# A graph layer with a routed expert layer: one more group of statistics lead and another first chunk in block 0, a later norm, an earlier combine

## The diff under test

Four edits. In block 0, the statistics of group c + 6 instead of c + 5 follow the scalars of group c + 4 on VectorE. At the start, ScalarE splits chunk 0 before the third group is normalised, VectorE interleaves the two halves' subtraction with `zl`, and TensorE puts the third group's transpose between the halves of chunk 0; `zl` is computed ahead of `u`, with a semaphore of its own for `u`. In later blocks `ln_scalars`, `block_norm` and `row_scalars` are each written one chunk later. In the stage of the pairs, `combine` of the pair before stands first in its step instead of after `with_bias`.

```diff
 # ScalarE, start of block 0
             turned_copy(0)
             start_apply(1)
-            start_apply(2)
+            split_hi(0, 0)
             z_hi(0)
             turned_copy(1)
-            split_hi(0, 0)
+            start_apply(2)
             start_apply(3)
 # ScalarE, later blocks
-                if c == 8:
+                if c == 9:
                     block_norm(q, s)
 # VectorE, z_lo: zl first, then u
-                if g == 0:
-                    dve.wait_ge(gb_in, 16)
...
                 nc.vector.tensor_tensor(zl[:, sl]..., ALU.subtract).then_inc(zl_done, 1)
+                if g == 0:
+                    dve.wait_ge(gb_in, 16)
+                nc.vector.tensor_tensor(u[:, sl]..., ALU.add).then_inc(u_done, 1)
 # VectorE, block 0
             ln_scalars(2, 0)
+            split_lo(0, 0, [0])
             z_lo(0)
+            split_lo(0, 0, [1])
+            start_stats(4)
+            ln_scalars(3, 1)
+            start_stats(5)
             for c in range(NC):
-                if c == 0:
-                    ln_scalars(3, 1)
-                split_lo(0, c)
-                if c == 0:
-                    start_stats(4)
+                if c >= 1:
+                    split_lo(0, c)
                 if c + 1 < NC:
                     z_lo(c + 1)
                 if c + 4 < NC:
                     ln_scalars(c + 4, c % 2)
-                if c + 5 < NC:
-                    start_stats(c + 5)
+                if c + 6 < NC:
+                    start_stats(c + 6)
 # VectorE, later blocks
-                if c == 7:
+                if c == 8:
                     ln_scalars(ln_index(q))
-                if c == 8:
+                if c == 9:
                     row_scalars(q, s)
 # VectorE, a pair's step (steps2)
+                if p is None or p >= 1:
+                    combine(i - 1, (k - 1) % RING, reused)
                 if not last or k + 2 < RING:
                     ln_lo2(i + 2, k % 2)
...
                 with_bias(i, k, es[2 * k:2 * k + 2])
-                if p is None or p >= 1:
-                    combine(i - 1, (k - 1) % RING, reused)
 # TensorE, z_and_u
                 if g >= 2:
-                    pe.wait_ge(zl_done, g - 1)
+                    pe.wait_ge(u_done, g - 1)
 # TensorE, start of block 0
             turn_norm(1, 1)
-            pe.wait_ge(turned_done, 2)
-            turn_norm(2, 0)
             z_and_u(1)
             for c in range(NC):
                 pe.wait_ge(zl_done, c + 1)
-                chunk(0, 0, c)
+                if c == 0:
+                    chunk(0, 0, 0, [0])
+                    turn_norm(2, 0)
+                    chunk(0, 0, 0, [1])
+                else:
+                    chunk(0, 0, c)
```

More of the change, by code:

```diff
@@ L197, in bass_gnn_moe_kernel @@
         turned_done, zu_done, zh_done, zl_done = sem("turned_done"), sem("zu_done"), sem("zh_done"), sem("zl_done")
+        u_done = sem("u_done")
         agt_done, ag_turned, pre_done, x2_done = sem("agt_done"), sem("ag_turned"), sem("pre_done"), sem("x2_done")
@@ L508, in _, with split_lo @@
         def _(dve):
-            def split_lo(b, c):
-                for h in range(HC):
+            def split_lo(b, c, hs=range(HC)):
+                for h in hs:
                     j = c * HC + h
@@ L538, in z_lo @@
                 dve.wait_ge(zh_done, g + 1)
-                if g == 0:
-                    dve.wait_ge(gb_in, 16)
                 zu = ps[:, ZB[g % 2]:ZB[g % 2] + 2, :].rearrange("p a (b d) -> p (a b) d", b=4)
-                nc.vector.tensor_tensor(u[:, g * BN:(g + 1) * BN].rearrange("p (t d) -> p t d", t=BT), zu[:, 0::2, :],
-                                        gbb[:].unsqueeze(1).to_broadcast([P, BT, D]), ALU.add)
                 sl = slice(g * BN, (g + 1) * BN)
@@ L547, in z_lo @@
                                         ALU.subtract).then_inc(zl_done, 1)
+                if g == 0:
+                    dve.wait_ge(gb_in, 16)
+                nc.vector.tensor_tensor(u[:, sl].rearrange("p (t d) -> p t d", t=BT), zu[:, 0::2, :],
+                                        gbb[:].unsqueeze(1).to_broadcast([P, BT, D]), ALU.add).then_inc(u_done, 1)
             start_stats(0)
@@ L990, in split_product, with chunk @@
                 return nc.tensor.matmul(dst, al, bh, start=False, stop=stop)
-            def chunk(b, s, c):
-                for j in range(c * HC, (c + 1) * HC):
+            def chunk(b, s, c, halves=range(HC)):
+                for j in [c * HC + h for h in halves]:
                     pe.wait_ge(lo_done, b * NH + (j + 1))
```

## The computation

```python
def layernorm(x): return (x - mean(x)) / sqrt(var(x) + 1e-5)

n = layernorm(x)
x = x + relu(concat([n, adj @ n]) @ W + bias)          # graph layer, W is 256 x 128
H = gelu(layernorm(x) @ W1 + b1)                       # 128 -> 512, exact gelu
probs = softmax(H @ Wg + bg)                           # 8 experts
e = argmax(probs)                                      # one expert for each row
x = x + probs[e] * (H @ Wd[e] + bd[e])                 # 512 -> 128
```

## Baseline

| what | before |
| --- | --- |
| median time of 3 | 999.72 us (998.9 to 1000.6) |
| the profiled execution's own time | 998.62 us |
| its span | 996.8 us |
| TensorE matmul busy | 960.8 us (96%) |
| TensorE weight loads busy | 790.4 us (79%) |
| VectorE busy | 804.0 us (81%) |
| ScalarE busy | 729.5 us (73%) |
| GpSimd busy | 397.3 us (40%) |
| HBM traffic over the span | 296 GB/s |

### One profiled run, no edit

The page is one execution under the profiler, slowest core; times in us unless marked ns, Lnnn a source line. Parts: engine busy times, 40 slices in busy tenths (PEclk is TensorE's granted clock), DMA queues, the critical chain, the costliest instruction groups (busy, mean ns, idle before and its releaser), DMA issues. The chain is left out here.

```text
span 996.8 us, 16321 instructions
## 1 busy us (share of the span) xinstructions
PE 960.8 (96%) x4984; PEld 790.4 (79%) x4985; DVE 804.0 (81%) x1358; ACT 729.5 (73%) x967; POOL 397.3 (40%) x446
## 2 busy tenths in 40 slices
PE   5899999999999999999999999999999999999995
PEld 4677787878787878787878787878787878899994
DVE  4777888888888888888888888888888898557663
ACT  6777787878777777777777777777777777554552
POOL 5773202424242424242424242423232325477655
PEclk9999999999999999999999999999999999999998
DMA  8765899999999999898999998989999987023220
GB/s 306 240 220 217 350 354 349 347 338 357 352 350 349 341 353 351 344 351 344 350 345 356 338 358 337 362 332 369 375 400 363 372 327 252 26 72 103 84 71 30
DMA packets 59402, 294.91 MB, mean 296 GB/s; under 512 B 8778, under 2 KB 19533, under 8 KB 26593
## 3 DMA queue, kind: packets, MB, share of 16 engines
q1 hardware_dynamic: 54864, 285.80, 77.0%
q0 software_dynamic: 4352, 8.53, 2.4%
q10 hardware_dynamic: 144, 0.07, 0.0%
HBM read 285.24 MB, written 9.65 MB: 296 GB/s over the span
## 5 line engine op out<-in xcount | busy, mean ns | idle before, releaser
L514 DVE TENSOR_TENSOR lo<-raw,hi 128x1024 fp32r<-128x1024 f32 x512 | 612.0, 1222 | 62.6 <-ACT hi L354 42.9
L354 ACT CAST hi<-raw 128x1024 fp32r<-128x1024 f32 x512 | 533.2, 1053 | 148.2 <-PE ps L990 143.5
L988 PE MATMUL ps<-hi,zh 128*128 128x512 f32 x1024 | 408.3, 399 | 10.8 <-DVE lo L514 10.3
L990 PE MATMUL ps<-hi,zl 128*128 128x512 f32 x1024 | 399.9, 391 | 0.0
L989 PE MATMUL ps<-lo,zh 128*128 128x512 f32 x1024 | 399.2, 390 | 0.0
L988 PEld LDWEIGHTS ps<-hi,zh 128*128 128x128 f32 x1024 | 192.2, 188 | 73.2 <-DVE lo L514 19.7
L990 PEld LDWEIGHTS ps<-hi,zl 128*128 128x128 f32 x1024 | 192.2, 188 | 41.6
L989 PEld LDWEIGHTS ps<-lo,zh 128*128 128x128 f32 x1024 | 192.5, 188 | 36.9
L909 POOL TENSOR_TENSOR ms<-st 128x4 f32<-128x4 f32 x32 | 33.8, 1057 | 329.5 <-DVE st L521 325.8
L934 POOL DMA_INDIRECT buckets<-rows,slot x64 | 68.5, 1070 | 162.0 <-DVE slot L663 146.8
L925 POOL TENSOR_TENSOR ex<-cst,df 128x32 f32<-128x32 f32 x16 | 99.7, 6229 | 46.4 <-DVE df L630 46.4
(11 more groups left out here) (105 smaller groups left out, 755.7 us busy)
## 6 DMA issues: line engine op xcount, KB each, us to landing
raw<-in_adj SPq DMA_DIRECT2D x256, 1024.0 KB, 5.8
xg<-in_x SPq DMA_DIRECT2D x32, 256.0 KB, 4.9
u<-buckets SPq DMA_DIRECT2D x72, 66.0 KB, 2.0
u<-in_wd SPq DMA_DIRECT2D x4, 512.0 KB, 7.8
out<-o,ids POOLq DMA_INDIRECT x72, 2.3
buckets<-rows,slot POOLq DMA_INDIRECT x64, 5.1
buckets<-padrows SPq DMA_DIRECT2D x9, 66.0 KB
u<-in_bd SPq DMA_DIRECT2D x1, 512.0 KB, 8.3
```

The costliest lines, as they stand in the source:

```text
L354: act.copy(hi[:, j % HL, :], raw[:, c % RAW, h, :]).then_inc(hi_done, 1)
L514: nc.vector.tensor_tensor(lo[:, j % HL, :], raw[:, c % RAW, h, :], hi[:, j % HL, :].bitcast(F32), ALU.subtract).then_inc(lo_done, 1)
L988: nc.tensor.matmul(dst, ah, bh, start=start, stop=False)
L990: return nc.tensor.matmul(dst, al, bh, start=False, stop=stop)
```

## Forecast, written ahead of the run

The prediction took TensorE to bound the kernel almost everywhere, so only its waits could give time back. Terms 6.6 + 0.5 + 1.3 + 1.5 = 9.9 us off 999.72 gave 989.9 us, likeliest 990.5, range 987 to 995.5 us.

## On the chip

Run time went down by 1.8%.

The changed kernel took 981.74 us (median of 4 runs, 980.74 to 982.01) against 999.82 us for the kernel before (4 runs, 998.9 to 1000.6). The ratio is 0.9816, with a 95% interval of 0.9804 to 0.9829: 18.1 us faster.

A forecast was written before the change was run, and what follows sets the result against it.

The forecast's parts named there:

- The closed loop in block 0: Block 0: VectorE and GpSimd wait for each other; statistics one group further ahead bring a chunk from 5.68 to 5.17 us.
- Its size: Block 0: the loop exists for about 11 chunks at 0.6 us each, 6.6 us, plus about 0.5 us from the start.
- the new start: Start of block 0: some steps get earlier and the third group's scalars later, about 0.5 us gained (estimate).
- Blocks 1 to 15, the step that failed: Blocks 1 to 15: later scalars take a wait off VectorE; TensorE waited only 2.6 us in all, so 1.3 us gained.
- The pairs: Stage of the pairs: TensorE does not wait for the combine; earlier combines start the last eight stores earlier, about 1.5 us.
- The danger named for a slower time: Block 0: VectorE holds up GpSimd's small operations, groups take over 5.9 us, 11 chunks lose 0.3 us each; about 1003 us, slower 0.03.

## Looking back

### Why the prediction was right in direction and about half the size

The forecast was 990.5 us in a range of 987 to 995.5 us; the time was 981.74 us, below that range. (Its sum, 9.9 us off 999.72, is 989.8 and not 989.9 us.) It had the direction and the mechanism of block 0 right, missed where TensorE waits in the later blocks and among the pairs, and sized all three terms too small: 7.1 us for block 0 (measured 8.4), 1.3 us for blocks 1 to 15 (measured 6.9) and 1.5 us for the pairs (measured 3.2).

**The main cause of the gain** is that VectorE's waits for GpSimd's reciprocal deviation no longer hold up the subtraction that feeds TensorE. In block 0 one more group of statistics lead takes that wait away (1.28 us before, none after): this edit alone takes the kernel from 999.38 to 991.45 us, 7.9 us, and taking it back out of the changed kernel costs 7.6 us. In blocks 1 to 15 the scalars, one chunk later, still stand ahead of a subtraction, but VectorE waits there 0.94 us in a middle block instead of 2.07, and TensorE's starts stay 0.23 us apart: with the scalars and the norm moved and nothing else, 999.14 becomes 992.23 us, 6.9 us, and putting only VectorE's scalars back into the changed kernel costs 6.7 us. (Both costs are by the ratios to the kernel before; by the times themselves they are 6.7 and 6.5 us.) The earlier combine alone brings 3.2 us. The parts (8.4 with all edits to block 0, 6.9 and 3.2 us) sum to 18.5 us, against 18.1 measured together: they add up within the spread.

- *The closed loop in block 0.* The forecast said that VectorE waits for GpSimd while GpSimd waits for the statistics written behind that wait, and that one group of lead opens the loop and leaves TensorE as the bound. This was right: the period of a chunk fell from 5.68 to 4.93 us and TensorE became fully busy there. The windows of 30 to 80 us (us; busy us and instructions of each engine; granted clock; DMA share; GB/s) before:

```profile
30.00:80.00 50.00, 45.03 (x209) 35.38 (x209) 38.82 (x77) 39.95 (x71) 37.92 (x81) 1.00 0.63 215
```

and after, TensorE first and GpSimd fifth:

```profile
30.00:80.00 50.00, 50.00 (x245) 42.25 (x244) 43.88 (x84) 45.81 (x82) 24.49 (x81) 1.00 0.73 258
```

- *Its size.* The forecast took 0.6 us a chunk over 11 chunks, plus 0.5 us for the start, 7.1 us; measured were 8.4. The term came from the listed waits (0.51 to 0.69 us), which start at the recorded end of the matmul before. By starts, TensorE's first matmul of a chunk came 2.40 us after the start of the eight products ahead of it where 1.54 us is enough, so the pause was 0.86 us in a typical chunk; 0.35 us of it lay under the recorded end of those products. From chunk 1 to chunk 11, ten periods, TensorE took 57.25 us before and 49.32 after, 7.9 us less. The 0.5 us for the new start cannot be told from nothing.
- *Blocks 1 to 15, the step that failed.* The forecast said that TensorE waits only 2.6 us there in all and counted half of that, 1.3 us; alone the edit brought 6.9 us. The step that failed is that the sum of the waits which the profile lists was taken for all the waiting. In each of about 12 middle blocks TensorE lost 0.31 us at chunk 7, in a distance of 0.43 us between two starts and then one of 0.34, each instead of 0.23, and the list shows none of it. The time from one block to the next was 49.66 us before and 49.30 after; 12 such blocks make 4.3 us, and the first and last block, with a listed wait of 0.96 and 1.26 us, give most of the rest of the 5.9 us that the starts show (0.9 and 0.7 us).
- *The pairs.* The forecast said that the combine does not hold TensorE, and that only the queue of the last eight stores starts earlier, for 1.5 us. The queue gave 1.65 us, so that term held. The other half-sentence was wrong among the first pairs, where expert products waited for the combine: the pairs took 1.2 us less with the combine moved alone.
- *The danger named for a slower time* was that a VectorE without pauses would hold up GpSimd's small operations beyond the chunk's period. In block 0 it did not happen: GpSimd now waits 1.89 us for ScalarE, begins 0.4 us before the subtraction ends (45.23 against 43.32 + 2.34 = 45.66 us), and needs 3.0 us for a group (45.23 to 48.27) in place of 4.6 (53.29 to 57.85). The same effect is there in the later blocks, 8.8 us for a group in place of 6.7, but off TensorE's path.

### What to carry to other kernels

Measure what a pipelined engine loses by the distance between the starts of neighbours, and against the distance where nothing waits: a list of waits that counts from modelled ends hid 0.35 us in each chunk of block 0, and a stall of 0.31 us in each middle block, which was most of the largest miss. Where an in-order engine waits for a slower helper, try that wait behind the work which feeds the bounding engine, or one item later; here moving two short steps by one chunk was worth 6.7 us without any less work. And where two engines each wait for the other within one iteration, try one more item of lead: here it took the loop out and was worth 7.9 us.

### What the runs showed of the hardware that was not expected

GpSimd's small operations grow from 0.20 us to 1.04 to 1.28 us when VectorE subtracts beside them, and a group of them takes longer where VectorE pauses less. In a middle block before, GpSimd's nine operations took 513.38 to 520.11 us, 6.7 us; with the scalars a chunk later they took 501.78 to 510.59 us, 8.8 us. The one chunk more that VectorE gave them (12 matmuls 0.23 us apart, some 2.7 us) shortened its wait there only from 2.07 to 0.94 us. GpSimd in the middle block of the changed kernel, with the subtractions:

```profile
505.26 1.23 DVE L515 TENSOR_TENSOR lo<-raw,hi 128x1024 fp32r<-128x1024 f32 x1
505.26 1.28 POOL L916 TENSOR_TENSOR md<-md 128x4 f32<-128x4 f32 x1
506.40 0.28 DVE L628 TENSOR_REDUCE lg<-ps 128x32 f32<-128x128 f32 x1
506.50 0.20 POOL L917 TENSOR_TENSOR ve<-vs,cst 128x4 f32<-128x4 f32 x1
...
507.10 2.58 DVE L515 TENSOR_TENSOR lo<-raw,hi 128x1024 fp32r<-128x1024 f32 x2 [0.41 <-ACT hi L355]
507.20 1.18 POOL L922 TENSOR_TENSOR ve<-md,vs 128x4 f32<-128x4 f32 x1
508.46 2.13 POOL L924 TENSOR_TENSOR rs<-ve,cst 128x4 f32<-128x4 f32 x1
510.62 0.16 DVE L527 SCALAR_TENSOR_TENSOR nm<-ms,rs 128x4 f32<-128x4 f32 x1 [0.94 <-POOL rs L924]
```

Beside the subtraction, which reads two tensors of on-chip memory, an operation takes as long as it does (1.28 beside 1.23 us); beside the reduction, which reads the accumulators, it takes 0.20 us. The Trainium skill, on the page "SBUF — State Buffer", section "SBUF: two separate sides", says that a VectorE operation with two SBUF inputs and a GpSimd operation that reads SBUF lock each other out of a shared port pair for a whole instruction. The trace agrees: 1.28 against 0.20 us.

At the start, the same eight products of the second group took from 16.51 to 19.73 us, 3.2 us, in the profiled execution of the changed kernel and from 15.94 to 17.58 us, 1.6 us, in that of the kernel with the edits to block 0 alone, whose instructions there are the same. In the kernel with VectorE's scalars put back, again with the same block 0, they took 3.2 us (16.49 to 19.71). The granted clock is shown as 1.00, the level of 2.4 GHz, in these stretches, so the traces do not say why; it moves the end of block 0 by 1.3 us (chunk 14 starts at 89.13 and at 87.86 us) from one execution to another.
